# Two groups of constant products and a later end stamp for the experts woven with an attention

### Which function is being tuned?

```python
def _L3_ffn_ref(...):
    shared = _silu_and_mul(x @ shared_gate_up_w.T) @ shared_down_w.T
    shared = shared * jax.nn.sigmoid(x @ shared_gate_w.T)
    probs = jax.nn.softmax((x @ gate_w.T).astype(jnp.float32), axis=-1)
    routing_weights, selected_experts = jax.lax.top_k(probs, TOP_K)
    for e in range(E):
        w_e = jnp.where(selected_experts == e, routing_weights, 0.0).sum(-1)
        h = _silu_and_mul(x @ w13[e].T) @ w2[e].T
        combined = combined + w_e[:, None] * h.astype(jnp.float32)
    return shared + combined

def _L0_attn_ref(...):
...
    att = jnp.einsum('bhqd,bhkd->bhqk', q, k) / math.sqrt(D)
    att = jnp.where(causal[None, None], att, -jnp.inf)
    att = SOFT_CAP * jnp.tanh(att / SOFT_CAP)
    att = jax.nn.softmax(att, axis=-1)
...
x = _layernorm(x + _L0_attn_ref(x, ...))
...
x = _layernorm(x + _L3_ffn_ref(x, ...))
```

### What was edited?

The experts' last step gets the stamp 240 instead of 228, and the end of their closing 312 instead of 300. TensorE gets two groups of sixteen constant products (128 x 128 by 128 x 384) in the woven stage: one between the wait ahead of the gates' transposes and these transposes, and one ahead of the first product of the first down projection, behind a new wait for the bank `pg` to have been read.

```diff
                 moe = Experts(nc, c, core, "h3", ring, X, XT, identf, both("wr"), W["idx"][:, :], eps,
-                              scratch["gates"], given, next_x, stamps((0.0, 0.0), (0.22, 38.0), (1.0, 228.0),
-                                                                       (1.2, 300.0)), True)
+                              scratch["gates"], given, next_x, stamps((0.0, 0.0), (0.22, 38.0), (1.0, 240.0), (1.2, 312.0)), True)
...
         def down(k, i):
             p, h = self.steps[k]
             if i == 0:
+                if k == 0 and self.shared:
+                    pe.wait_ge(self.opened, upto[1])
+                    Core.busy(self.pg, 16)
                 pe.wait_ge(self.split, upto[k])
...
             elif step[0] == "gates":
                 if self.shared:
                     pe.wait_ge(self.up_done, upto[1] - 1)
+                    Core.busy(self.pg, 16)
                 turn_gates()
```

### What does the profiler show before the change?

One profiled execution on the slowest core, in us unless ns is written; L12 is line 12 of the kernel. 1 busy time (PEld: TensorE's weight loads), 2 busy tenths in 40 slices (PEclk: granted clock), 3 DMA queues, 4 the chain that ended last, 5 costly groups with the idle time before them and its releaser, 6 DMA issues. The chain is left out here.

```text
span 4088.3 us, 84716 instructions
## 1 busy us (share of the span) xinstructions
PE 3628.5 (89%) x32526; PEld 2735.4 (67%) x32526; DVE 2350.7 (57%) x5487; ACT 1946.6 (48%) x3116; POOL 983.4 (24%) x1701
## 2 busy tenths in 40 slices
PE   5789998998979998898897999889899799888998
PEld 3468666776657766676665786567676577656776
DVE  6554586655436458665543645856544355585656
ACT  5952356344664336534566432653456642364421
POOL 4502132313210213221321021422232001242212
PEclk7999999998989999999998999999999899999999
DMA  5620000101212000100221200010021120001012
GB/s 186 238 83 32 6 2 4 52 1 55 82 40 85 24 1 2 53 3 1 71 68 48 93 6 1 2 55 1 1 94 50 42 93 6 1 2 45 2 58 95
DMA packets 59505, 182.55 MB, mean 45 GB/s; under 512 B 8534, under 2 KB 10328, under 8 KB 54520
## 3 DMA queue, kind: packets, MB, share of 16 engines
q1 hardware_dynamic: 59128, 177.43, 12.1%
HBM read 148.44 MB, written 28.97 MB: 43 GB/s over the span
## 5 line engine op out<-in xcount | busy, mean ns | idle before, releaser
L788 DVE TENSOR_REDUCE a_MX<-a_S 128x1 f32<-128x512 f32 (+2 forms) x864 | 445.5, 552 | 68.1 <-PE a_S L599 55.6
L732 ACT ACTIVATE a_P<-a_S 128x1024 f32<-128x1024 f32 (+1 forms) x360 | 333.1, 939 | 290.4 <-PE a_S L572 289.9
L1332 ACT ACTIVATE next_a_P<-next_bank 128x1024 f32<-128x1024 f32 (+1 forms) x240 | 225.3, 939 | 238.9 <-PE next_bank L1260 197.9
L595 PE MATMUL a_S<-a_KT,a_QT 96*128 96x512 bf16 (+2 forms) x864 | 284.8, 332 | 42.3 <-DVE a_MX L788 39.7
L572 PE MATMUL a_S<-a_QT,a_KT 99*128 99x128 bf16 (+6 forms) x1680 | 283.2, 276 | 3.8 <-ACT a_P L732 2.6
L2728 POOL TENSOR_TENSOR h_hl<-h_g,h_hh 128x512 fp32r<-128x512 f32 (+1 forms) x102 | 131.1, 1286 | 451.9 <-DVE h_hh L133 451.9
L1339 ACT ACTIVATE next_a_P<-next_a_P 128x1024 f32<-128x1024 f32 (+1 forms) x240 | 231.4, 966 | 0.0
L635 PE MATMUL a_O<-a_P,a_Vh 128*32 128x128 f32 (+1 forms) x5184 | 224.6, 276 | 4.4 <-POOL a_P L336 3.0
L336 POOL TENSOR_SCALAR_AFFINE_SELECT a_P<-a_P 128x128 f32<-128x128 f32 (+2 forms) x360 | 126.3, 363 | 365.2 <-ACT a_P L732 342.8
L1284 PE MATMUL next_bank<-next_a_P,next_a_Vh 128*32 128x128 f32 x3456 | 150.8, 290 | 55.6 <-ACT next_a_P L1339 39.4
L635 PEld LDWEIGHTS a_O<-a_P,a_Vh 128*32 128x32 f32 (+1 forms) x5184 | 182.0, 118 | 24.2 <-issue 11.4
(11 more groups left out here) (1155 smaller groups left out, 10389.7 us busy)
## 6 DMA issues: line engine op xcount, KB each, us to landing
h_shares<-gates SPq DMA_DIRECT2D x48, 256.0 KB, 4.4
f3uph<-cut_wup_h SPq DMA_DIRECT2D x12, 768.0 KB, 6.3
f3upl<-cut_wup_l SPq DMA_DIRECT2D x12, 768.0 KB, 7.7
f_w0f<-tern_w0f SPq DMA_DIRECT2D x6, 1024.0 KB, 6.2
f3dnh<-cut_wdn_h SPq DMA_DIRECT2D x15, 384.0 KB, 3.3
f3dnl<-cut_wdn_l SPq DMA_DIRECT2D x15, 384.0 KB, 3.9
X<-in_x SPq DMA_DIRECT2D x8, 512.0 KB, 3.6
out_tokens<-X SPq DMA_DIRECT2D x8, 512.0 KB, 2.6
```

Source lines behind the costliest of these rows:

```text
L595: last = nc.tensor.matmul(dst, QT[0:ROWS, u, 0, qb * P:(qb + 1) * P], KT[0:ROWS, u if kper else 0, 0, a * P:e * P], start=True, stop=(e <= ...
L732: nc.scalar.activation(Pb[(u * NS + s) % NPB][:, 0:w], src[:, 0:w], ACT.Exp, scale=50.0 if cap else scale).then_inc(exp_done, 1)
L788: nc.vector.tensor_reduce(MX[:, qb, (a // 4):(a // 4) + 1], S1[(u * NC + ci) % 2][:, 0:(e - a) * P], AX.X, ALU.max).then_inc(mx_taken, 1)
L1332: nc.scalar.activation(self.Pb[g % self.NPB][:, 0:w], self.Sp[g % 2][:, 0:w], ACT.Tanh, scale=0.25 / 50.0).then_inc(self.tanh_done, 1)
```

### What were the times without the change?

| what | value |
|---|---|
| time, median of 3 runs | 4088.61 us (4086.57 to 4095.01) |
| the profiled execution's own time | 4090.05 us, span 4088.3 us |
| busy share of TensorE (PE), VectorE (DVE), ScalarE (ACT), GpSimd (POOL) | 89%, 57%, 48%, 24% |
| mean granted TensorE clock | 0.969 of full |
| the first woven stage | about 895 to 1218 us of the span |

### What was predicted before the run?

In the thrice-run woven stage, first a ring of mutual waits, then TensorE, then ScalarE's softmax was taken to set the pace; 4.2 - 2.0 - 5.0 + 4.7 = +1.9 us a round, 5.7 in three, gave 4094 us, range 4080 to 4108.

### Faster or slower?

New time over old: 1.0025, so close to no change.

The kernel after the change takes 4098.94 us (median of 11 runs), the kernel before 4086.57 us in runs beside it: a ratio of 1.0025 with a 95% interval of 1.0016 to 1.0033, so slower by about a quarter of a per cent (10 us; the interval spans 6.5 to 13.5; the quotient of the two medians, 1.0030, lies inside it).

A forecast was written before the change was run, and what follows sets the result against it.

The forecast's parts named there:

- no change beyond 0.2%: Whole kernel: 4094 us, the likeliest outcome, chance 0.43, against 0.24 for faster and 0.33 for slower.
- The price of the products: Woven stage: sixteen products ahead of the gates' transposes cost some 4.8 us, transposes return about 0.6, so +4.2 a round.
- the gain of the stamps: Woven stage, each round: -2.0 us for moved attention segments, -5.0 for the closing's second half, +4.7 behind the last exponential.
- the first group fills no idle time: Ahead of the gates' transposes: the products stand behind TensorE's wait, at the clock that idle time has lowered.
- this shifts the ring by 4.2 us: Routing and normalisation before the attention: VectorE waits for ScalarE's square root, which follows the delayed gate copies; +4.2 us.
- the second group costs about nothing: Ahead of the first down projection: it delays TensorE into a stretch where VectorE is late by as much; about 0.
- the -2.0 us for 4.3 segments of attention: Segments move from the tail, 1.7 us of ScalarE each, into the dense part, 1.24 us of TensorE each.
- The closing's second half: Stage's end: 5 us of ScalarE move behind the last exponential, -5.0; scaling, store and load of X then follow, +4.7.
- the strongest way to slower: Second group ahead of the first down projection isn't absorbed: 4.8 us more a round, 4108 us.

### Why was the prediction close in time, and which of its terms were off in size?

The main cause of the slowdown is the first group of sixteen products. It stands behind a wait of TensorE instead of in it, and delays ScalarE's copies of the gates, its square root and VectorE, which the stage waits for until the attention begins. From the first routing product to the first tanh (the ring, in what follows), the mean of the fifteen stages without a group behind that wait is 70.3 us, and of the nine with it 73.4: 3.1 us a stage, 9.3 in three. With this group alone the kernel was slower by 1.0015 (1.0006 to 1.0024), with both groups alone by 1.0020, with the whole change by 1.0025 (4098.94 us against 4086.57); with the whole change but the products issued ahead of their waits it was at 1.0000 (0.9991 to 1.0009).

- The forecast was 4094 us in a range of 4080 to 4108, and no change beyond 0.2% as the likeliest. The time lies in the range; the ratio of 1.0025 lies beyond the 0.2%. The steps of the mechanism were right, and two terms of the sum were off in size. Their sum was +1.9 us a stage; the phases give 3.1 - 0.4 = +2.7, some 8 us in three stages, inside the 6.5 to 13.5 us that the measured interval allows. What may remain beyond 8 isn't assigned to any part. The price of the products was forecast 1.1 us too high and the gain of the stamps 1.9 us too high; the two partly cancel, and so far the closeness of the total is luck.

- That the first group fills no idle time: right. TensorE idled 4.24 us ahead of it in the first stage after, 4.43 at this place before, and the transposes that it was put ahead of started 5.3 us later. The clock explains the length: over the sixteen products behind the idle time the granted clock was 0.50 of full, the lower of the two levels (1.2 and 2.4 GHz), and they took 5.49 us; issued behind running work they had 1.00 and took 2.94. The Trainium skill says in "TensorE: Matmul & The Clock Gate", section "What's actually happening", that the array's clock is at half by default and released by activity; the trace agrees, with 0.50 behind the idle time and 1.00 behind running work.

- That this shifts the ring by 4.2 us, 4.8 for the group less 0.6 that the transposes return: right for the delay that reaches VectorE, too much for the ring, which grew by 3.1. (Sixteen products at the 0.32 us that were estimated come to 5.1, not to 4.8; over the nine stages the group held up the transposes by 4.8.) The transposes and the copies returned 0.4, so VectorE went on 4.4 us later. The step that failed took VectorE's own work behind that as fixed. In the kernel before, VectorE's next instruction, of 128 x 160 elements, ran beside GpSimd's rotation and took 1.25 us; delayed until GpSimd was done, it took 0.24, and the first of the two multiplications of 128 x 960 behind it took 1.16 instead of 1.85, while the second took 1.15 in both. That is 1.7 us less than in the kernel before, and 1.0 less than the mean of the fifteen stages, in nine of which the first instruction was short already (0.24 to 0.32 us). The last 0.3 us of the difference stays open. The Trainium skill says in "SBUF — State Buffer", section "Who interferes with whom", that a VectorE instruction with two inputs in SBUF contends with a GpSimd instruction that reads SBUF; the multiplications agree with it, since the one that took 1.85 us began 0.8 us before GpSimd's last instruction of the rotation ended. That the port is the reason was not tested by a run of its own.

- That the second group costs about nothing: right as far as the runs can tell. With it alone the ratio was 1.0007 with an interval (0.9998 to 1.0017) that holds 1, and the ring was 70.5 us against 70.3.

- That the stamps gain 2.3 us a stage: too much; it was 0.4 (5.4 us less up to the last exponential, 5.0 more behind it), and with the stamps alone the ratio was 1.0003 (0.9994 to 1.0012). The term that was off is the -2.0 us for 4.3 segments of attention that leave the stage's tail, where ScalarE needs 1.7 us for each, for its dense part, where experts and attention share TensorE and a segment should take 1.24. In the tail ten exponentials became five, so five segments moved; the tail shrank by 12.5 us, some 4.9 of them for the closing's second half and 7.6 for the segments, where 7.3 were forecast. At the full clock the dense part grew by 6.0 us (227.44 to 233.47), 1.2 a segment, as priced. What the sum lacked is the clock: with the later stamps TensorE waits 3.23 us for VectorE some 29 us behind the first tanh, where it waited 0.87 before, and behind this wait the granted clock was at half for 3.4 us or more in eight of nine stages. With 3.4 us of it the dense part took 234.95 us, 1.5 more, and the gain of the move was all but gone. That the longer wait brings the clock down fits the order of events; no run tested it alone. The closing's second half did as forecast: taken from ahead of the last exponential, it comes back behind it, since the stage then ends with scaling, store and load of X, 7.1 us behind the last exponential, where it ended with the attention's result at 2.9.

- That the strongest way to slower is the second group: wrong. The kernel is slower than forecast because the stamps gained less, while the first group cost three quarters of its forecast price.

### What carries over to other kernels?

A filler that is to keep an engine's clock up has to be issued ahead of the wait, into storage that is free at that moment; behind the wait it starts when the waiting is over, here at half the clock, and its length is added to whoever waits for the next instruction. Ask of every instruction put behind a wait what is still pending there: here nothing was. And where a new merge order moves work from a part that one engine bounds into a part that another bounds, the work's own time there is not the whole price: look for the waits that the new order opens, and at the granted clock behind them. Idle time of TensorE is to be compared only between traces that hold the same number of its products: here 29 missing ones of a stage looked like 1.8 us of idling.

### What did the runs show beside it?

Filling the idle time rightly gained nothing that shows: with both groups ahead of their waits, the gates' transposes ran at full clock (0.60 us for four instead of 1.01), TensorE still waited 2.42 us for VectorE ahead of them in the first stage, and the ring stayed at 70.6 us. The ring alone varies between 68.9 and 73.7 us from stage to stage in the kernels without the first group behind its wait, more than the change's effect on one stage; the comparison of two traces would have given +1.6 us, the fifteen and nine stages give 3.1.
